# One transformer block in fp32: the FFN as seven half-size products per 512 tokens in place of eight

### Which function is being tuned?

```python
x = L0_attn_x                                   # (4, 1024, 1024) float32
mod = (_silu(L0_c) @ L0_wmod).reshape(4, 6, 1, -1)
sa, ca, ga, sb, cb, gb = (mod[:, k] for k in range(6))
ga = (2 * (ga >= 0) - 1) * jnp.maximum(jnp.abs(ga), 0.25)     # gb in the same way
h = _layernorm(x) * (1 + ca) + sa
x = x + ga * attn(h)      # q, k, v of width 256; softmax(q k^T / 16) v; times Wo, plus bo
h = _layernorm(x) * (1 + cb) + sb
# FFN: h (B, S, 1024), weight (1024, 1024), one LoRA adapter of rank 16 per batch, or none
y = h @ weight.T + bias + (h @ A[b].T) @ B[b].T
x = x + gb * y
```

### Which lines change?

Each 512 tokens (a unit, g = 0 to 7) are a 2 by 2 block product: two halves of tokens by two halves of the 1024 inputs (A11 to A22, in `hf`), times two halves of inputs by two halves of outputs. It is done by seven products of half-size blocks, each 256 x 512 x 512 in 24 matmuls of 512 columns, from four sums and differences of the token blocks ("SS") and four of the weight blocks ("WS", "WS2", made once for all batches). P11B is accumulated on P11 and P21 on P22 in PSUM, P12B on P12; P11 is first copied to SBUF ("PC"). The other sums ("C6", "CQ", "C22", "C12", "C21") are made by VectorE. The LoRA part leaves the weight: "U" multiplies the unsplit fp32 tokens by the batch's A, 64 rows of output, two positions of the array in turn, and one more matmul of 512 columns per 128 tokens and product adds it, with the bias, to four of the seven products. The centring and scaling of the norm ("NM") moves from VectorE to ScalarE, the gate and the final sum go to GpSimd ("GA") for all but C11's gate and the last output. A ring of three buffers holds the split token sums ("RH", "RL"). In the lists of all engines, transpositions and sums for a later product stand ahead of evictions of an earlier one.

```diff
+GROUP = 64
+HALF = 2 * P
+UNITS = 2 * B
+RING = 3
+
+P11, P11B, P12, P6, P22, P12B, P21 = range(7)
+PRODUCTS = 7
+FIRST_OF = {P11: "C11", P6: "C6", P12: "C12", P22: "C21"}
+
...
+    ("U", (1, 1), "D", ("T", 3, 0)), ("F", (1, 0, 0), "C", ("T", 3, 1)), ("F", (1, 0, 1), "C", None),
+    ("F", (1, 1, 0), "C", None), ("F", (1, 1, 1), "C", None), ("F", (1, 2, 0), "A", ("C21", 0)),
+    ("F", (1, 2, 1), "A", None), ("T", (4, 0), "B", ("U", 1, 0)), ("F", (1, 3, 0), "D", ("U", 1, 1)),
+    ("T", (4, 1), "C", ("C11", 1)), ("F", (1, 3, 1), "D", None), ("F", (1, 4, 0), "B", ("T", 4, 0)),
+    ("F", (1, 4, 1), "B", None), ("F", (1, 5, 0), "A", None), ("F", (1, 5, 1), "A", None),
+    ("T", (5, 0), "C", ("T", 4, 1)), ("T", (5, 1), "D", ("C6", 1)), ("F", (1, 6, 0), "B", None),
+    ("F", (1, 6, 1), "B", None), ("U", (2, 0), "A", ("C12", 1)), ("U", (2, 1), "C", ("T", 5, 0)),
...
-    ("F", (1, 0, 0, 1, 0), "C", ("F", 1, 0, 0, 0)), ("F", (1, 0, 0, 1, 1), "C", None),
-    ("F", (1, 0, 0, 1, 2), "C", None), ("W", (1, 5), "A", ("W", 1, 4)), ("W", (1, 6), "D", ("T", 6, 0)),
-    ("F", (1, 0, 0, 1, 3), "C", None), ("F", (1, 1, 0, 0, 0), "B", ("T", 6, 1)), ("T", (7, 0), "A", ("W", 1, 5)),
-    ("F", (1, 1, 0, 0, 1), "B", None), ("T", (7, 1), "C", ("F", 1, 0, 0, 1)), ("W", (1, 7), "D", ("W", 1, 6)),
-    ("F", (1, 1, 0, 0, 2), "B", None), ("PP", (2, 0), "A", ("T", 7, 0)), ("F", (1, 1, 0, 0, 3), "B", None),
...
+                elif what == "GA":
+                    g, name = i
+                    k = out_no(g, name)
+                    slot = k % RING
+                    h = OUTPUTS[name][2]
+                    part = q_sum if name == "C22" else s_sum
+                    if name == "C11":
+                        pool.wait_ge(c11_made, g + 1)
+                    else:
+                        gated = 3 * g + ("C22", "C12", "C21").index(name)
+                        if name == "C22":
+                            pool.wait_ge(c22_made, g + 1)
+                        elif name == "C12":
+                            pool.wait_ge(c12_made, g + 1)
+                        else:
+                            pool.wait_ge(c21_made, g + 1)
+                        gate = gate_bc[:, h * BANK:(h + 1) * BANK].unsqueeze(1).to_broadcast([P, 2, BANK])
+                        nc.gpsimd.tensor_tensor(part[:, :, :], part[:, :, :], gate, ALU.mult).then_inc(y_gated, 1)
+                        pool.wait_ge(y_gated, gated + 1)
+                    pool.wait_ge(ld_res[slot], 16 * (k // RING + 1))
+                    nc.gpsimd.tensor_tensor(res[slot][:, :, :], res[slot][:, :, :], part[:, :, :], ALU.add).then_inc(y_made, 1)
...
+                elif what == "NM":
+                    n = i[0]
+                    act.wait_ge(nb_made, 2 * n + 2)
+                    for k in range(2):
+                        act.wait_ge(ld_xs[k], 16 * (n + 1))
+                        nc.scalar.activation(xs[:, k, :], xs[:, k, :], ACT.Identity, bias=nb[:, 1, k:k + 1],
...
                 elif what == "AF":
                     n, half = i
                     b, j, r = round_of(n)
+                    g = 2 * b + j
                     act.wait_ge(h_turned, 2 * n + half + 1)
                     act.wait_ge(mod_made, 4)
+                    if g > 0:
+
+                        act.wait_ge(ring_lo_made, ring_no(g - 1, (P6, P12B, P22, P21)[2 * r + half]) + 1)
                     for cc in range(4):
                         ct = 4 * half + cc
-                        part = ps[:, cc * 2 * P:(cc + 1) * 2 * P]
-                        nc.scalar.activation(part, part, ACT.Identity, bias=modT[:, PLACE[SB], b, ct:ct + 1],
+                        nc.scalar.activation(hf_block(r, half)[:, cc, :], ps[:, cc * HALF:(cc + 1) * HALF], ACT.Identity,
+                                             bias=modT[:, PLACE[SB], b, ct:ct + 1],
                                              scale=modT[:, PLACE[CB], b, ct:ct + 1]).then_inc(h_affine, 1)
-                    act.wait_ge(h_affine, 4 * (2 * n + half) + 4)
-                    nc.scalar.activation(h_tile(h_hi, n, half), ps[:, :].rearrange("p (c n) -> p c n", c=4),
-                                         ACT.Copy).then_inc(h_hi_made, 1)
+                elif what == "RH":
+                    g, product = i
+                    q = ring_no(g, product)
...
+                elif what == "RH":
+                    g, product = i
+                    q = ring_no(g, product)
+                    slot = q % RING
+                    if product in (P11, P11B, P21):
+                        n = 2 * g + (product == P21)
+                        half = 0 if product == P11 else 1
+                        act.wait_ge(h_affine, 4 * (2 * n + half + 1))
+                    else:
+                        act.wait_ge(s_made, 4 * g + {P12: 0, P22: 1, P6: 2, P12B: 3}[product] + 1)
+                    if q >= RING:
+                        act.wait_ge(f_done, 2 * (q - RING + 1))
+                    elif slot == 2:
+                        act.wait_ge(pv_done, 4 * B)
+                    src = {P11: hf_block(0, 0), P11B: hf_block(0, 1), P12: ring_f[slot][:, :, :], P6: hf_block(0, 0),
+                           P22: hf_block(1, 0), P12B: hf_block(0, 1), P21: hf_block(1, 1)}[product]
+                    nc.scalar.activation(ring_hi[slot][:, :, :], src, ACT.Copy).then_inc(ring_hi_made, 1)
...
+                elif what == "PC":
+                    g, t = i
+                    act.wait_ge(f_done, f_count(g, P11, t))
+                    if g > 0:
+                        act.wait_ge(c21_made, g)
+                    else:
+                        act.wait_ge(pt_done, QT * B)
...
-                elif what == "NM":
-                    n = i[0]
-                    dve.wait_ge(rstd_made, 2 * B + n + 1)
-                    for k in range(2):
-                        nc.vector.tensor_scalar(xs[:, k, :], xs[:, k, :], mv[:, k, 0:1], rstd[:, 1, k:k + 1],
-                                                ALU.subtract, ALU.mult).then_inc(x_normed, 1)
-                elif what == "HL2":
-                    n, half = i
-                    dve.wait_ge(h_hi_made, 2 * n + half + 1)
-                    nc.vector.tensor_tensor(h_tile(h_lo, n, half), ps[:, :].rearrange("p (c n) -> p c n", c=4),
...
+                elif what == "AL":
+
+                    b = i[0]
+                    wait(dve, u_done, 4 * b)
+                    if b == 0:
+                        dve.wait_ge(ld_a, 16)
+                        link(nc.vector.memset(a_used[:, :, NL * RANK:GROUP], 0.0))
+                    out = a_used[:, :, 0:RANK]
+                    for n in range(NL):
+                        a_n = a_turned[:, :, n * RANK:(n + 1) * RANK]
+                        if n == 0:
+                            link(nc.vector.tensor_scalar(out, a_n, picked_n[:, n, b:b + 1], None, ALU.mult))
+                        else:
+                            link(nc.vector.scalar_tensor_tensor(out, a_n, picked_n[:, n, b:b + 1], out, ALU.mult, ALU.add))
+                    for copy in (1, 2):
...
                 elif what == "WS":
-                    b, n = i
-                    slot = n % 2
-                    dve.wait_ge(lora_done, 8 * b + n + 1)
-                    wait(dve, w2_lo_made, 8 * b + n - 1)
-                    dve.wait_ge(ld_w2t[slot], 16 * (4 * b + n // 2 + 1))
-                    nc.vector.tensor_tensor(w_sum[:, slot, :], w2t[:, slot, :], ps[:, :], ALU.add).then_inc(w_sum_made, 1)
+
+                    n, half = i
+                    c2 = slice(2 * half, 2 * half + 2)
+                    low, high = w2_fl[n][:, c2, :], w2_fh[n][:, c2, :]
+                    if n == P6:
+                        dve.wait_ge(ld_w2[P6], 16)
+                        dve.wait_ge(w2_summed, half + 1)
+                        nc.vector.tensor_tensor(low, low, w2_fl[P12][:, c2, :], ALU.subtract).then_inc(w2_summed, 1)
+                        return
+                    dve.wait_ge(ld_w2[n], 32)
+                    nc.vector.tensor_tensor(low, low, high, ALU.subtract).then_inc(w2_summed, 1)
...
-                    nc.vector.tensor_tensor(gated[:, :].rearrange("p (t n) -> p t n", t=2),
-                                            ps[:, :].rearrange("p (t n) -> p t n", t=2), gate, ALU.mult).then_inc(y_gated, 1)
...
-                    nc.vector.tensor_tensor(res[:, slot, :], res[:, slot, :], gated[:, :], ALU.add).then_inc(y_made, 1)
...
+                elif what == "UL":
+                    g, r = i
+                    dve.wait_ge(u_rounded, 2 * g + r + 1)
+                    nc.vector.scalar_tensor_tensor(u_rows[:, r, :], u_rows[:, r, :].bitcast(F32), z_neg, ps[:, 0:HALF],
+                                                   ALU.mult, ALU.add).then_inc(u_made, 1)
+                elif what == "SS":
+
+                    g, product = i
+                    b = g // 2
+                    a11, a12, a21, a22 = hf_block(0, 0), hf_block(0, 1), hf_block(1, 0), hf_block(1, 1)
```

(310 more changed lines are left out.)

336 lines of the change are left out of this document (170 added, 166 removed), and 508 rows, old and new, of tables (ACT_ORDER, DVE_ORDER, PE_ORDER, POOL_ORDER).

### What does the profiler show before the change?

How to read it: one execution, slowest core, us unless ns; L and a number is a source line. 1 busy time by engine, 2 the same in 40 slices (tenths; PEclk the granted TensorE clock), 3 DMA queues, 4 the chain that set the end, 5 groups by cost and what they waited for, 6 DMA issues and landing times.

```text
span 1032.8 us, 13028 instructions
## 1 busy us (share of the span) xinstructions
PE 1007.9 (98%) x5213; PEld 830.4 (80%) x5213; DVE 659.0 (64%) x830; ACT 312.8 (30%) x468; POOL 235.5 (23%) x181
## 2 busy tenths in 40 slices
PE   4999999999999999999999999999999999999996
PEld 3867678889888888889898788888888888888885
DVE  5966767598543685543858557866686687477622
ACT  2424334132431322422253423413441433143300
POOL 0000000423202122020312033343333323232411
PEclk9999999999999999999999999999999999999998
DMA  9997764765104353033344146646562755464321
GB/s 365 404 332 287 262 229 145 282 233 191 49 8 165 114 204 122 1 117 129 142 156 140 47 153 234 229 145 222 190 213 92 249 171 183 137 228 154 113 79 65
DMA packets 54428, 180.23 MB, mean 175 GB/s; under 512 B 5872, under 2 KB 6432, under 8 KB 54368
## 3 DMA queue, kind: packets, MB, share of 16 engines
q1 hardware_dynamic: 45152, 146.33, 41.4%
q0 software_dynamic: 9072, 33.03, 8.5%
q10 hardware_dynamic: 144, 0.03, 0.0%
HBM read 145.72 MB, written 33.64 MB: 174 GB/s over the span
## 4 chain that ended last, share of the span: by engine, by line
PE 95%; DMA 2%; DVE 1%; SPq 1%; ACT 0%; issue 0%; DVEq 0%; ACTq 0%
PE pairA L1420 8%; PE pairA L1421 8%; PE pairA L1422 8%; PE pairD L1420 7%; PE pairD L1421 7%; PE pairD L1422 7%; PE pairC L1420 7%; PE pairC L1421 7%; PE pairC L1422 7%; PE pairB L1420 6%; PE pairB L1422 6%; PE pairB L1421 6%; DMA w_raw<-in_wqkv 2%; PE pairB L1625 1%; PE pairB L1552 1%; PE pairC L1465 1%
## 5 line engine op out<-in xcount | busy, mean ns | idle before, releaser
L956 POOL TENSOR_TENSOR res<-res,row_bc 128x1024 f32<-128x1024 f32 x32 | 83.7, 2627 | 87.7 <-DMA res<-x_dram 79.0
L943 POOL TENSOR_TENSOR xr<-xr,row_bc 128x1024 f32<-128x1024 f32 x32 | 81.4, 2551 | 90.4 <-DMA xr<-in_x 89.9
L1420 PE MATMUL pairD<-w_hi,h_hi 128*128 128x256 f32 (+1 forms) x256 | 87.0, 340 | 0.0
L1421 PE MATMUL pairD<-w_lo,h_hi 128*128 128x256 f32 (+1 forms) x256 | 86.6, 338 | 0.0
L1422 PE MATMUL pairD<-w_hi,h_lo 128*128 128x256 f32 (+1 forms) x256 | 86.3, 337 | 0.0
L948 POOL DMA_DIRECT2D x_dram<-xr x32 | 18.2, 568 | 259.2 <-DVE xr L1326 259.2
L1117 ACT ACTIVATE w_hi<-w_sum 128x1024 fp32r<-128x1024 f32 x32 | 33.9, 1059 | 118.9 <-DVE w_sum L1370 118.6
L1421 PE MATMUL pairA<-w_lo,h_hi 128*128 128x256 f32 (+1 forms) x192 | 65.0, 338 | 0.0
L1420 PE MATMUL pairA<-w_hi,h_hi 128*128 128x256 f32 (+1 forms) x192 | 64.8, 338 | 0.0
L1422 PE MATMUL pairA<-w_hi,h_lo 128*128 128x256 f32 (+1 forms) x192 | 64.8, 337 | 0.0
L1420 PE MATMUL pairC<-w_hi,h_hi 128*128 128x512 f32 x160 | 63.1, 394 | 0.0
(11 more groups left out here) (358 smaller groups left out, 2551.9 us busy)
## 6 DMA issues: line engine op xcount, KB each, us to landing
wm<-in_wmod SPq DMA_DIRECT2D x40, 512.0 KB, 5.6
xr<-in_x SPq DMA_DIRECT2D x34, 512.0 KB, 3.9
z_cols<-in_x_cols SPq DMA_DIRECT2D x32, 512.0 KB, 6.1
x_dram<-xr POOLq DMA_DIRECT2D x32, 512.0 KB, 3.2
xs<-x_dram SPq DMA_DIRECT2D x32, 512.0 KB, 4.4
w2t<-in_w2t SPq DMA_DIRECT2D x32, 512.0 KB, 4.4
res<-x_dram SPq DMA_DIRECT2D x32, 512.0 KB, 6.4
out_y<-res POOLq DMA_DIRECT2D x31, 512.0 KB, 3.2
```

Of the source, the lines that this page charges most:

```text
L943: nc.gpsimd.tensor_tensor(xt, xt, row_bc[:, :], ALU.add).then_inc(residual_made, 1)
L956: nc.gpsimd.tensor_tensor(rt, rt, row, ALU.add).then_inc(residual2_made, 1)
L1420: nc.tensor.matmul(out, left[0], right[0], start=first, stop=False, skip_group_check=True)
L1421: nc.tensor.matmul(out, left[0], right[1], start=False, stop=False, skip_group_check=True)
```

### How fast was the old version?

| | |
|---|---|
| time, median of 3 runs | 1035.11 us (1034.94 to 1036.31) |
| span of the profiled execution | 1032.8 us |
| TensorE matmul busy | 1007.9 us (98%), 5213 matmuls |
| VectorE busy | 659.0 us (64%) |
| ScalarE busy | 312.8 us (30%) |
| GpSimd busy | 235.5 us (23%) |
| granted TensorE clock | 1.00 but in the last slice |
| chain that ended last | PE 95%, DMA 2%, VectorE 1%, SPq 1% |

### Faster or slower?

Change in run time: +2.2%.

The changed kernel takes 1058.51 us (median of 4, 1057.59 to 1058.79) against 1035.48 us before (1034.94 to 1036.31): a ratio of 1.0221, 95% interval 1.0206 to 1.0235. It is slower by 23 us. The span of the profiled execution grew from 1032.8 to 1056.7 us.

The account below looks back on a forecast made before the run. The prediction took TensorE to bound the FFN, busy 199.6 of 200 us between 600 and 800 us. From 1035 us, -30 us on TensorE and +5 us of waits gave 1010 us, range 1002 to 1024.

Parts of the forecast that it names:

- 192 matmuls fewer give -44 us: TensorE in the FFN: eight units go from 192 to 168 product matmuls, one following another after 0.23 us, so -44 us.
- U costs 14 us, TensorE gains 30: TensorE in the FFN: U's 128 fp32 matmuls at 0.107 us each add 14 us; TensorE's sum is -30 us.
- 5 us of waits at the start and in the units: Allowance of 5 us for TensorE waits, mainly at the FFN start, where VectorE also gets seven weight blocks' sums and rests.
- The weight blocks, priced only as 24 operations of VectorE, and their loads at nothing: FFN start: sums and rests of seven weight blocks, about 24 VectorE operations at 1.35 us; no term for their loads.
- Both VectorE and GpSimd fit in the units: Per unit of about 46 us, VectorE needs some 29 us and GpSimd some 26; PSUM pairs are freed late occasionally.
- The end stays as long as it was: Kernel end: a gate, a sum and a store, taking as long as before, so no change in time.
- The strongest way to the other side is U without overlap (+14 us) and GpSimd's chain (+24 us): Units: U's two positions do not overlap, GpSimd's C12-C21-C11 chain holds a PSUM pair; ends at 1043 us; chance of slower 0.05.

### Why was the prediction wrong?

The forecast was 1010 us, the outcome 1058.5. The main cause of the slowdown is the start of the FFN. TensorE, which before had stood 1.0 us in all from 536 us on, stood 26.7 us, all of it by 717 us, and 23 of its 512-column matmuls ran at the half clock, which lost 4.6 us more. The two longest stops, 9.0 and 7.6 us, both ended a wait for a load that landed 10.7 and 11.7 us after its issue, behind 3 MB of weight blocks; VectorE stood until it was there, with what TensorE needed next in its fixed list. Changes to that start alone took back 20 of the 23 us: with the 2 KB of start indices loaded early the kernel took 1048.8 us; with the loads of x put ahead of the weights besides, which gave nothing more, and the three late weight blocks neither loaded nor worked on, it took 1037.9 us. These losses fell on a gain that was itself less than half of what was forecast.

- **"192 matmuls fewer give -44 us": nearly right.** Their number fell as counted. Per 512 tokens the 512-column matmuls, each counted to the start of the next one, took 41.9 us where they had taken 46.9: 5.1 us less and not 5.5, so some 40 us in all, as their mean distance rose from 0.231 to 0.234 us.
- **"U costs 14 us, TensorE gains 30": wrong by a factor of two.** The price came from rows of an earlier fp32 product that show 48 matmuls in 2.77 us. The source has 24 there: one fp32 matmul of the source is two rows of the trace. The 128 matmuls of U were multiplied by about the price of one row: two of those rows, at 0.058 us each, are 0.115 us, and the 0.107 us of the forecast stands in no row. In the changed kernel U shows as 256 rows (four groups of 64), and with three quarters of U left out 192 rows less freed 19.2 us of TensorE, 0.100 us a row, so U costs about 26 us; by the starts in the trace it is 3.6 us per 512 tokens, 29 us in all. Per 512 tokens the kernel so gained 5.1 less 3.6, or 1.5 us (50.2 to 48.7), some 12 us in all. The chain of waits of the changed kernel shows the U of 512 tokens as two groups of 16 rows:

```profile
756.10 1.88 PE pairA L1889 x16
757.98 1.73 PE pairC L1889 x16
```

  Each is 8 matmuls of 256 columns in about 1.8 us, 0.22 us each with two positions in turn. If the two overlap fully, one alone would take about 0.44 us, an estimate; no run had one alone. That they overlap is borne out by the rows: one lasts 0.38 us, its end being modelled by the profile, and the next starts 0.11 us after it, and with four positions in turn a matmul of that width took 0.115 us, half as much as with two. The Trainium skill, "FP8 and Floating Point Precision" (TensorE Precision Notes), says that true FP32 takes four passes through the array; four times 256 columns at 2.4 GHz would be 0.43 us, an estimate by that page, and the trace agrees as far as the two positions overlap fully, with 0.22 us each.

- **"5 us of waits at the start and in the units": wrong, and the step that decided the sign.** The place was named rightly, but priced as an amount of work for VectorE (24 operations at 1.35 us in a stage busy to 70%). At the two long stops work was not what was short: in 540 to 600 us VectorE was busy 35 of 60 us, and right before the stops ended it had stood 8.1 and 10.1 us. What counts is when the input of an operation lands and what stands behind it in the list. The start indices landed 10.7 us after their issue, since 3 MB of weights were ahead of them on the queue; VectorE stood the 8.1 us at the cast that reads them, with the softmax evictions behind it, and TensorE 9.0 us. Loading them earlier, or reading them later on VectorE, gave the same 10 us (1048.8 and 1048.4 us). The Trainium skill, "DMA: Bandwidth & Descriptors" (Queues, rings and completion order), says that SyncE owns one queue row, with one ring on each of the 16 DMA engines, and that each DMA engine consumes descriptors in ring order; the trace agrees: the loads of 64 to 256 KB issued right behind the indices landed after 10.6 to 11.1 us too.
- **The weight blocks, priced only as 24 operations of VectorE, and their loads at nothing: wrong.** With the indices early, moving the loads of x ahead of the weight blocks changed nothing (1048.7 us): a 7.4 us wait for the residual sum turned into 5.4 us for ScalarE's scale and shift and 2.9 us at the second product, because a 1 MB weight block, issued late and behind 2 MB of another, landed after 11.8 us, and its rounding stands ahead of the scale and shift in ScalarE's list. Leaving out the loads of the three late blocks (5 MB) gave 7.0 us, and leaving out their sums and splits 3.8 us more: so here work counted too. They were loaded this late because their buffers lie on those of the attention and are free only when its last products are done.
- **"Both VectorE and GpSimd fit in the units": right as it stands, with little to spare.** From 800 to 1000 us TensorE never stood. VectorE was busy 34 us per 512 tokens and GpSimd 28, where the forecast had 29 and 26. But with U cut to a quarter (and the indices early and x ahead), 9.5 of the 19.2 us taken from TensorE came back as waits: had U been as cheap as forecast, part of the gain could still have been lost.
- **"The end stays as long as it was": wrong by 3 us.** After the last matmul starts, 9.7 us passed before and 13.0 us now. The chain of waits of the changed kernel shows it; TensorE's last matmul starts at 1043.7 us:

```profile
1033.26 2.40 POOL q_sum L1055
...
1035.73 2.41 POOL res L1058
...
1039.34 3.44 POOL s_sum L1055
...
1042.85 3.22 POOL res L1058
...
1046.14 0.70 DVE s_sum L1632
```

  The last output shares a buffer with the one before it, whose gate and sum GpSimd does in 6.7 us, and VectorE has to wait for them. The pair before took GpSimd 4.8 us, with VectorE standing.
- **"The strongest way to the other side is U without overlap (+14 us) and GpSimd's chain (+24 us)": half of its number came true, by another cause.** U cost 12 to 15 us more than forecast, but because each of its matmuls is two of the rows that the price came from; that its positions did not overlap is not what the rows above show. No pair was held in the units. What made the kernel slower was the order and the number of the loads at the start of the FFN, which this way did not have.

The terms sum up as 12 gained in the units, 26 more of standing, 4.6 at the half clock and 3 at the end: +22 of the 24 us of span. The rest is not attributed. With the indices early and the late blocks out, the kernel was still 2.8 us slower than before. In that run TensorE stood 10.3 us from 536 us on, 9.3 more than before, so waits of the start that no run took away are left; the largest are 2.8 and 2.2 us. Two orders were not tried: P12B's block is loaded behind P21's 2 MB although its product comes first, and ScalarE and VectorE split P12B's block ahead of P22's, although P22's block is loaded earlier and its product comes first.

### What carries over to other kernels?

A count of matmuls prices the steady part; the sign of such a change can be set by its one-time start. List, for each operation that moves ahead of an eviction, the load that it waits for, what is queued before that load, and which evictions stand behind the operation; a 2 KB load cost 10 us here. And take the price of a matmul from as many rows as one matmul of the source makes: compare the count in the trace with the count in the source.

### What did the runs show of the hardware?

- GpSimd and VectorE took turns where both worked on operands in SBUF. The groups by line of the changed kernel from 620 us on (busy, mean ns):

```profile
L1058 POOL TENSOR_TENSOR res<-res,s_sum 128x1024 f32<-128x1024 f32 x23 | 69.3, 3011 | 55.5 <-DVE s_sum L1589 54.3
L1564 DVE TENSOR_TENSOR hf<-ring_f,hf 128x1024 f32<-128x1024 f32 x8 | 23.0, 2871 | 0.4
L1568 DVE TENSOR_TENSOR hf<-hf 128x1024 f32<-128x1024 f32 x8 | 9.7, 1213 | 0.0
```

  Two VectorE sums of the same size and kind took 2871 and 1213 ns; the forecast had 1353. GpSimd's sum took 3011 ns where a sum of that size had taken 2627 ns before, and 2.4 us where VectorE stood. Rows of both engines in order of time show why:

```profile
810.02 2.40 POOL L1055 TENSOR_TENSOR s_sum<-s_sum,gate_bc 128x1024 f32<-128x1024 f32 x1
812.50 3.27 POOL L1058 TENSOR_TENSOR res<-res,s_sum 128x1024 f32<-128x1024 f32 x1
810.11 3.39 DVE L1564 TENSOR_TENSOR hf<-ring_f,hf 128x1024 f32<-128x1024 f32 x1
816.78 1.21 DVE L1568 TENSOR_TENSOR hf<-hf 128x1024 f32<-128x1024 f32 x1
845.43 1.23 DVE L1617 TENSOR_TENSOR s_sum<-pairD,u_sum 128x1024 f32<-128x1024 f32 x1 [0.20 <-PE pairD L1916]
```

  VectorE's sum starts 0.1 us after GpSimd's product and ends 1.1 us after it, about its own length. Seven of the eight sums of L1564 began while GpSimd was at work and ended 1.1 us after GpSimd's operation did; all eight of L1568 ran while GpSimd stood. The sum at 845.4 us, which reads PSUM, took 1.23 us with GpSimd at work beside it. This is read from one trace; no run took GpSimd's work away.
- After standing for 9.0 us TensorE ran 5.7 us at the half clock, and after other stops of 2.2 to 7.6 us in these runs the half clock came back too, though not after each: behind a stop of 2.2 us at 684.6 us of the changed kernel the clock was 0.56 until 688.5 us, and behind the same stop in the run with the indices early it was 1.00. The kernel before, which from 536 us on stood 0.5 us at most at a time, kept 1.00 from 540 to 1000 us.
